# Expert down products in full fp32 with output dims on partitions, turned to slot rows during the next expert

## The edit

- The down product is turned round: the raw fp32 weights are the stationary operand, and the hidden values (fp32, unsplit, all six blocks kept) the moving one, 260 columns wide. Dims 0 to 127 of the output take six matmuls, dims 128 to 191 six more, whose even and odd hidden blocks go to the lower and the upper 64 partitions of one bank.
- ScalarE copies both results to SBUF. In the next expert, after the third of its twelve gate and up products, TensorE turns them back to slot rows: three transposes of 128 columns and three matmuls by `fold`, two stacked 64x64 identities, which also add the two halves. ScalarE scales them there, behind the third gate activation.
- The rounding and splitting of the hidden values and of the down weights is gone, on ScalarE and VectorE. `ids` has four buffers in place of two, so that the add reads it directly, and the loop body covers four experts.
- The token list's parts start at the third product in place of the first; the first quarter of the later gate and up weights is rounded ahead of the down copies. The load of the next down weights waits for the down products in place of a split.

```diff
 IDMID = 1040
+TURN_BACK_AT, SCALE_AT, LIST_AT = 3, 2, 2
...
-        raw, hi, lo = ([(t[f"gu_{kind}{q}"], t[f"d_{kind}{q}"]) for q in range(2)] for kind in ("raw", "hi", "lo"))
-        ids_out = [sb(f"ids_out{p}", [SLOTP, 3], U32) for p in range(2)]
+        raw, hi, lo = ([t[f"gu_{kind}{q}"] for q in range(2)] for kind in ("raw", "hi", "lo"))
+        d_raw = [t[f"d_raw{q}"] for q in range(2)]
...
-        hid = [sb(f"hid{p}", [128, CAP]) for p in range(2)]
-        hid_hi = sb("hid_hi", [128, FET, CAP], FP32R)
-        hid_lo = sb("hid_lo", [128, FET, CAP], FP32R)
+        hid = sb("hid", [128, FET, CAP])
+        y_main = sb("y_main", [128, CAP])
+        y_tail = sb("y_tail", [128, CAP])
         y = [sb(f"y{p}", [SLOTP, 3, D]) for p in range(2)]
         gate_b, up_b = bank[0:2], bank[2:4]
         x_b = [b[:, 0:CAP] for b in bank[4:6]]
-        down_b = [bank[6][:, 0:D], bank[7][:, 0:D], bank[4][:, 0:D]]
+        main_b, tail_b = bank[6][:, 0:CAP], bank[7][:, 0:CAP]
+        y_b = [bank[6][:, 0:D], bank[6][:, 256:256 + D], bank[7][:, 0:D]]
...
-            for e in range(2):
+            for e in range(4):
                 body(e, e, 3)
-            with eng.Fori(1, E // 2 - 2) as it:
-                for p in range(2):
-                    body(it * 2 + p, p, 3)
+            with eng.Fori(1, E // 4 - 1) as it:
+                for q in range(4):
+                    body(it * 4 + q, q, 3)
...
                 sp.wait_ge(s("gu_split"), 4 * (e - 2)) if not least(e, 3) else None
-                sp.dma_start(raw[p][0], a["expert_gu"][e]).then_inc(s(f"gu_loaded{p}"), 16)
-                sp.wait_ge(s("d_split"), 2 * (e - 2)) if not least(e, 3) else None
-                sp.dma_start(raw[p][1], a["expert_d"][e]).then_inc(s(f"d_loaded{p}"), 16)
+                sp.dma_start(raw[p], a["expert_gu"][e]).then_inc(s(f"gu_loaded{p}"), 16)
+                sp.wait_ge(s("down_done"), 2 * (e - 1))
+                sp.dma_start(d_raw[p], a["expert_d"][e]).then_inc(s(f"d_loaded{p}"), 16)
...
-                        if two and n_part < len(PARTS):
-                            list_tokens(e + 2, p, PARTS[n_part])
-                            n_part += 1
-
-            def down(e, p, one):
+                        if two and LIST_AT <= n_part < LIST_AT + len(PARTS):
+                            list_tokens(e + 2, p, PARTS[n_part - LIST_AT])
+                        n_part += 1
+                        if n_part == TURN_BACK_AT and not least(e, 1):
+                            turn_back(e - 1)
+
+            def down(e, p):
+                if not least(e, 2):
+                    pe.wait_ge(s(f"d_loaded{p}"), loads_of(e, p) - 16)
                 if not least(e, 1):
-                    pe.wait_ge(s("d_split"), 2 * e)
-                wh, wl = hi[p][1], lo[p][1]
-
-                early, late = range(FET - 2), range(FET - 2, FET)
-                for b, fs in ((0, early), (1, early), (0, late), (1, late), (2, range(FET))):
+                    pe.wait_ge(s("y_ready"), 3 * e)
+                w = d_raw[p]
+                for f in range(FET):
+                    pe.wait_ge(s("hid_ready"), FET * e + f + 1)
+                    last = nc.tensor.matmul(main_b, w[:, f, 0:MAIN], hid[:, f, :], start=(f == 0), stop=(f == FET - 1),
+                                            skip_group_check=True)
+                last.then_inc(s("down_done"), 1)
+                for f in range(FET):
+                    half = f % 2
+                    last = nc.tensor.matmul(tail_b[half * TAIL:(half + 1) * TAIL, :], w[:, f, MAIN:D], hid[:, f, :],
+                                            start=(f < 2), stop=(f >= FET - 2), skip_group_check=True)
+                last.then_inc(s("down_done"), 1)
+
+            def turn_back(e):
+
+                pe.wait_ge(s("y_kept"), 2 * e + 2)
+                for b in range(3):
                     n = THIRDS[b]
                     slots = slice(b * SLOTP, b * SLOTP + n)
-
-                    if fs[0] == 0 and not one:
-                        pe.wait_ge(s("y_ready"), 3 * e - 2 + b)
-                    if b == 2 and one:
-                        pe.wait_ge(s("x_ready"), 2 * e + 4)
-                    for f in fs:
-                        if b == 0:
-                            pe.wait_ge(s("hid_split"), FET * e + f + 1)
-                        for i, (xt, wt) in enumerate(((hid_hi, wh), (hid_hi, wl), (hid_lo, wh))):
-                            last = nc.tensor.matmul(down_b[b][0:n, :], xt[:, f, slots], wt[:, f, :],
-                                                    start=(f == 0 and i == 0), stop=(f == FET - 1 and i == 2),
-                                                    skip_group_check=True)
-                    if fs[-1] == FET - 1:
-                        last.then_inc(s("down_done"), 1)
-
-            def body(e, p, after):
+                    nc.tensor.transpose(y_b[b][0:n, 0:MAIN], y_main[:, slots], ident)
+                    last = nc.tensor.matmul(y_b[b][0:n, MAIN:D], y_tail[:, slots], t["fold"], start=True, stop=True,
+                                            skip_group_check=True)
+                    last.then_inc(s("y_turned"), 1)
+
+            def body(e, q, after):
+                p = q % 2
                 gate_up(e, p, after >= 2)
                 if after:
                     flip_rows(e + 1, 1 - p, e + 1 if after >= 2 else E - 2)
-                down(e, p, after > 0)
+                down(e, p)
 
             flip_rows(0, 0, 0)
             stay_awake(nc, t, bank[7], 6)
             experts(pe, body)
+            stay_awake(nc, t, bank[0], 4)
+            turn_back(E - 1)
 
...
-                if j < 4:
-                    if j == 0:
-                        if not least(e, 2):
-                            act.wait_ge(s(f"gu_loaded{p}"), loads_of(e, p) - 16)
-                            act.wait_ge(s("up_done"), FET * (e - 1))
-                    part = (slice(None), j // 2, j % 2, slice(None))
-                    nc.scalar.activation(hi[p][0][part], raw[p][0][part], ACT.Identity).then_inc(s("gu_rounded"), 1)
-                else:
-                    if j == 4 and not least(e, 2):
-                        act.wait_ge(s(f"d_loaded{p}"), loads_of(e, p) - 16)
-                        act.wait_ge(s("down_done"), 3 * (e - 1))
-                    part = (slice(None), slice((j - 4) * 3, (j - 3) * 3), slice(None))
-                    nc.scalar.activation(hi[p][1][part], raw[p][1][part], ACT.Identity).then_inc(s("d_rounded"), 1)
+                if j == 0 and not least(e, 2):
+                    act.wait_ge(s(f"gu_loaded{p}"), loads_of(e, p) - 16)
+                    act.wait_ge(s("up_done"), FET * (e - 1))
+                part = (slice(None), j // 2, j % 2, slice(None))
+                nc.scalar.activation(hi[p][part], raw[p][part], ACT.Identity).then_inc(s("gu_rounded"), 1)
...
                 act.wait_ge(t["got_in"][p], 24 * (e - p) + 48)
-                if not least(e, 2):
-                    act.wait_ge(s("y_ready"), 3 * e - 3)
-                    act.wait_ge(s(f"added{p}"), 24 * (e - p))
-                nc.scalar.activation(ids_out[p][:, :], ids[p][:, :], ACT.Identity)
                 nc.scalar.activation(score[p][:, :], got[p][:, :, bass.ds(e + SCORE, 1)].rearrange("p b o -> p (b o)"),
                                      ACT.Identity).then_inc(s("score_kept"), 1)
 
-            def body(e, p, after):
+            def keep_y(e):
+
+                act.wait_ge(s("down_done"), 2 * e + 1)
+                if not least(e, 1):
+                    act.wait_ge(s("y_turned"), 3 * e)
+                nc.scalar.activation(y_main[:, :], main_b, ACT.Identity).then_inc(s("y_kept"), 1)
+                act.wait_ge(s("down_done"), 2 * e + 2)
+                nc.scalar.activation(y_tail[:, :], tail_b, ACT.Identity).then_inc(s("y_kept"), 1)
+
+            def scale_y(e, p):
+
+                if not least(e, 2):
+                    act.wait_ge(s(f"added{p}"), 24 * (e - p))
+                act.wait_ge(s("score_kept"), e + 1)
+                for b in range(3):
+                    if b != 1:
+                        act.wait_ge(s("y_turned"), 3 * e + b + 1 + (b == 0))
+                    n = THIRDS[b]
+                    nc.scalar.activation(y[p][0:n, b, :], y_b[b][0:n, :], ACT.Identity,
+                                         scale=score[p][0:n, b:b + 1]).then_inc(s("y_ready"), 1)
+
+            def body(e, q, after):
+                p = q % 2
                 for f in range(FET):
                     n = e * FET + f
                     act.wait_ge(s("gate_done"), n + 1)
                     if not least(n, 2):
                         act.wait_ge(s("hid_ready"), n - 1)
                     nc.scalar.activation(gate[f % 2][:, :], gate_b[f % 2][:, 0:CAP], ACT.Silu).then_inc(s("gate_ready"), 1)
-                    if f > 0:
-                        if f == 1 and not least(e, 1):
-                            act.wait_ge(s("down_done"), 3 * e)
```

(139 more changed lines are left out.)

## The program it belongs to

```python
capacity = math.ceil(n / E * TOP_K)                       # 2080 / 16 * 2 = 260
topk_score, topk_ids = jax.lax.top_k(scores.T, capacity)  # each of 16 experts picks 260 tokens
xg = x[topk_ids]
gate = jax.nn.silu(jnp.einsum('ecd,efd->ecf', xg, Wg))    # 192 -> 768
up = jnp.einsum('ecd,efd->ecf', xg, Wu)
out = jnp.einsum('ecf,edf->ecd', gate * up, Wd)           # 768 -> 192
out = out * topk_score[..., None]
y = jnp.zeros((n, d), x.dtype).at[topk_ids.reshape(-1)].add(out.reshape(-1, d))
```

## Where the time went without the edit

| | before |
|---|---|
| median of 3 runs | 617.35 us (617.26 to 619.77) |
| profiled execution | 617.84 us, its span 616.0 us |
| TensorE matmul busy | 567.8 us (92%) |
| VectorE busy | 414.6 us (67%) |
| ScalarE busy | 331.8 us (54%) |
| GpSimd busy | 335.5 us (54%) |
| GpSimd adds to the output, L1495 | 48, 114.0 us, mean 2376 ns |
| GpSimd gathers, L901 | 48, 88.4 us, mean 1841 ns |
| share of the chain that ended last: GpSimd, issue | 19%, 13% |

### One profiled run, no edit

The page is one execution under the profiler, slowest core; times in us unless marked ns, Lnnn a source line. Parts: engine busy times, 40 slices in busy tenths (PEclk is TensorE's granted clock), DMA queues, the critical chain, the costliest instruction groups (busy, mean ns, idle before and its releaser), DMA issues. The chain is left out here.

```text
span 616.0 us, 12854 instructions
## 1 busy us (share of the span) xinstructions
PE 567.8 (92%) x4582; PEld 490.8 (80%) x4582; DVE 414.6 (67%) x816; ACT 331.8 (54%) x793; POOL 335.5 (54%) x197
## 2 busy tenths in 40 slices
PE   4999979999999999998999799999999999999980
PEld 4988745777777776576889779999999999999970
DVE  2344465777777777396666518888888888888830
ACT  4566226445454444376333236777776666777630
POOL 3666152234432380243222624888888888888644
PEclk9999989999999999999999989999999999999995
DMA  7439400000000000002401144667666666666211
GB/s 264 138 135 282 185 1 1 1 2 2 0 0 0 0 0 2 0 1 54 110 22 28 36 162 152 183 166 192 183 176 177 174 173 173 175 176 174 36 17 14
DMA packets 47822, 58.00 MB, mean 94 GB/s; under 512 B 31532, under 2 KB 40172, under 8 KB 45740
## 3 DMA queue, kind: packets, MB, share of 16 engines
q1 hardware_dynamic: 13484, 49.57, 23.8%
q0 software_dynamic: 34304, 7.99, 9.6%
HBM read 50.23 MB, written 7.06 MB: 93 GB/s over the span
## 5 line engine op out<-in xcount | busy, mean ns | idle before, releaser
L1495 POOL DMA_INDIRECT y_out<-f_y,f_ids_out x48 | 114.0, 2376 | 28.6 <-issue 16.0
L901 POOL DMA_INDIRECT got<-table,ids x48 | 88.4, 1841 | 33.0 <-issue 16.9
L345 POOL TENSOR_TENSOR b_kblk<-b_kT,s_headmask 96x1536 f32<-96x1536 f32 x15 | 41.7, 2781 | 86.5 <-ACT b_kT L518 86.5
L1308 PE MATMUL psum<-d_hi,f_hid_hi 128*87 128x192 f32 (+1 forms) x288 | 73.3, 254 | 0.0
L1308 PE MATMUL psum<-d_lo,f_hid_hi 128*87 128x192 f32 (+1 forms) x288 | 72.5, 252 | 0.0
L1308 PE MATMUL psum<-d_hi,f_hid_lo 128*87 128x192 f32 (+1 forms) x288 | 72.3, 251 | 0.0
L1282 PE MATMUL psum<-f_x_hi,gu_hi 128*128 128x260 f32 x192 | 64.4, 335 | 0.9 <-ACT f_gate L1374 0.7
L1432 DVE TENSOR_TENSOR gu_lo<-gu_raw,gu_hi 128x768 fp32r<-128x768 f32 x60 | 56.2, 957 | 5.6 <-ACT gu_hi L1338 5.0
L1453 DVE TENSOR_TENSOR f_hid<-f_gate,psum 128x260 f32<-128x260 f32 x96 | 40.5, 424 | 28.6 <-PE psum L1282 23.2
L1338 ACT ACTIVATE gu_hi<-gu_raw 128x768 fp32r<-128x768 f32 x60 | 50.2, 837 | 17.5 <-PE psum L1308 17.5
L1282 PE MATMUL psum<-f_x_lo,gu_hi 128*128 128x260 f32 x192 | 54.5, 284 | 0.0
(11 more groups left out here) (183 smaller groups left out, 1580.4 us busy)
## 6 DMA issues: line engine op xcount, KB each, us to landing
gu_raw<-expert_gu_in SPq DMA_DIRECT2D x16, 1536.0 KB, 8.3
d_raw<-expert_d_in SPq DMA_DIRECT2D x16, 576.0 KB, 6.7
a_raw<-patches_in SPq DMA_DIRECT2D x16, 512.0 KB, 4.1
table<-rows SPq DMA_DIRECT2D x3, 680.0 KB
y_out<-d_base SPq DMA_DIRECT2D x20, 78.0 KB
a_tok_w<-tok_w_in SPq DMA_DIRECT2D x1, 768.0 KB, 4.5
got<-table,ids POOLq DMA_INDIRECT x48
y_out<-f_y,f_ids_out POOLq DMA_INDIRECT x48, 6.7
```

Of the source, the lines that this page charges most:

```text
L345: eng.tensor_tensor(kblk[par][:, m, :, 0:HH * PATCHES].rearrange("p b (h k) -> p b h k", h=HH), kT[:, m, :, 1:SEQ].unsqueeze(2).broadcast_ ...
L901: nc.gpsimd.indirect_dma_start(out=t["got"][p][0:n, b, :], out_offset=None, in_=table, in_offset=bass.IndirectOffsetOnAxis(ap=t["ids"][p][ ...
L1308: last = nc.tensor.matmul(down_b[b][0:n, :], xt[:, f, slots], wt[:, f, :], start=(f == 0 and i == 0), stop=(f == FET - 1 and i == 2), skip ...
L1495: nc.gpsimd.indirect_dma_start(out=out, out_offset=bass.IndirectOffsetOnAxis(ap=ids_out[p][0:n, b:b + 1], axis=0), in_=y[p][0:n, b, :], in ...
```

## Expected

GpSimd and TensorE were taken to bound the expert stage almost equally, at 14.8 us an expert. Some 12 steady rounds, each 0.9 us shorter, give 11 us; later output costs about 1 us: 607 us, range 598 to 615.

## Measured

New time over old: 1.0462, so slower.

| | before | after |
|---|---|---|
| median | 617.88 us (617.26 to 619.77, 4 runs) | 653.38 us (642.14 to 658.23, 4 runs) |
| profiled execution, its span | 617.84, 616.0 us | 655.34, 653.5 us |
| TensorE matmul busy | 567.8 us | 579.9 us |
| VectorE busy | 414.6 us | 361.2 us |
| ScalarE busy | 331.8 us | 289.9 us |

The change is slower: ratio 1.0462, 95% interval 1.0328 to 1.0596. Executions of the changed kernel spread over 16 us, those of the kernel before over 2.5 us. So the traced rounds are longer than those of a middling execution.

The account below looks back on a forecast made before the run.

Parts of the forecast that it names:

- Step 1: On TensorE, 54 down matmuls (4.84 us) give way to 2.7 us plus about 0.5 us turning back, saving some 1.6 us an expert.
- Step 2: On GpSimd, less VectorE work cuts the stretching from 2.4 to about 1.45 us, and the round to 13.85 us.
- The 2.4 us of disturbance: Stretching of GpSimd's round by VectorE before the change; free of it the round would be some 12.4 us.
- Step 3: Behind the last down product, the first add and the turn, copies and scaling come later, costing about 1 us.
- The 12.8 us given as floor between adds: On GpSimd, an add waits for the last to land; at the tail two adds start 12.8 us apart.
- The way to the other side that was named: One-hot block and splits stretch gathers and adds as before, GpSimd stays at 14.8 us: 619 us; slower overall had chance 0.08.

## Review

### Why the prediction was wrong

The prediction was 607 us, from a TensorE saving and a GpSimd that would be disturbed less. The kernel took 653.38 us in the median of four executions; the two shorter ones, 642.14 and 651.41 us, are some 29 us above the kernel before, and the comparisons here go by them.

**Main cause.** The down result is turned back and scaled only in the middle of the next expert. That makes the add late, and GpSimd, which works in order, has this add ahead of the gather for the rows needed next; the late transfers then share the DMA engines with the weight loads, and TensorE waits for its rows. In a traced round the gather went out 9.4 us behind its ids; in the kernel before it was 1.9 us (ids at 448.30, gather at 450.17). With the turning and scaling put right behind the down products, and all else of the change kept, the kernel took 622.07 us, about 25 us less than the changed kernel, and the delay was 1.6 us.

**What makes the lateness so dear.** The weight loads go out right behind the down products, and the traces show two ways in which they meet the late transfers. In one they fall on the late gather. So it is in the changed kernel's rounds from 402 to 434 us, where the parts of a gather took 6.2 to 9.9 us to land and the rounds 15.4 and 16.4 us, and all along in an execution of 637.01 us of the kernel with the ids copied for the add, where no landing of an add between 420 and 570 us was longer than 7.7 us. In the other they fall on the third add, and as an add also waits until the one before has landed, the landing then sets the round. The third add took 11.07 us from its start to its landing; in the round of 17.06 us, 1.0 us lies between landing and next add, 5.0 us between the first and the third add, and 11.1 us in that landing. The rows of that add had been scaled 6.7 us before it began, so in such a round the landing holds it and no longer the scaling. The kernel with half of its down product left out shows the same loop, with landings of up to 13.9 us. Both the lateness and the loads are needed. With the loads cut to a small slice, and the turning back as late as in the changed kernel, the longest landing fell from 12.8 to 8.0 us and the kernel took 623.09 us. With the late turning undone and the loads in full it took the 622.07 us. The two are no sum: each of these cures alone brings back about 24 of the 29 us. The kernel before, with its loads delayed so that they met the adds, took only 620.82 us, as its gathers went out in time; but its landings grew to 9.2 us at most, and what 11 us would cost there isn't shown. That a transfer shares its DMA engines with the others in flight is also in the Trainium skill, "DMA: Bandwidth & Descriptors", section "Queues, rings and completion order": each engine takes its queue rows in turn, a packet at a time. The landings here agree, 11.07 us beside the loads, 7.8 us without them.

**Step 1, TensorE saves 1.6 us an expert: wrong in sign.** The prediction took an fp32 matmul of 260 columns to cost 0.22 us, from eight records in 1.95 us. Those eight records were four matmuls: the source issues four there, and each fp32 matmul leaves two records. Its cost is 0.47 us (six in 2.83 us), 3.9 times the 0.12 us between fp32r matmuls of the same width. "FP8 and Floating Point Precision" in the Trainium skill, section "TensorE Precision Notes", gives true fp32 four passes, and the trace agrees. With 4.28 us for the down products and 0.8 us for turning back, against 4.84 us, TensorE's work grew by about 0.2 us an expert. That is the smaller part of the loss: with the loads cut away the kernel ran at TensorE's pace, 15.0 us a round against 14.8, and took 5 us more than before. Leaving out half of the down product left the time at 651.87 us: TensorE waited for rows instead, and part of the saving was lost to a lower clock (granted 0.89 over 420 to 570 us), so that run alone wouldn't settle it; the 622.07 us with all of TensorE's work in place do.

**Step 2, VectorE disturbs GpSimd less, 0.95 us a round: right in direction, and worth nothing.** The 2.4 us of disturbance that it started from isn't added up from its rows, which show 1.5 us of it, on the third gather. The six indirect DMAs of a round took 11.6 us of GpSimd (2.12, 2.28, 3.17, 1.31, 1.29 and 1.43), against 13.0 us before. Part of that is only that the third gather had moved away from VectorE's one-hot block: with the turning put right behind the down products that gather took 2.94 us again, and the six 12.5 us. GpSimd spent the difference, and more, waiting 4 us for a landing.

**Step 3, the late output costs about 1 us once, at the end: this is the step that decided.** The prediction saw that the add comes later, and charged it only behind the last expert. It is paid in every round, through the order gather, add, gather, add of one engine. The 12.8 us given as floor between adds was read at the tail, where no weight load runs; beside the loads the same path took 17.06 us. The way to the other side that was named, GpSimd staying at 14.8 us for 619 us, wasn't the one that came.

**VectorE's wait for a landed add**, new with the four ids buffers, idles it 2.6 us a round. In the traced round TensorE didn't wait for it: VectorE was through with ids and hidden values at 506.65, and TensorE waited for gathered rows until 506.88. With the ids copied, so that this wait is gone, the two shorter executions took 637.01 and 638.99 us. So it isn't the main cause, but a part of up to some 10 us isn't excluded.

**A second price of waiting is the clock.** TensorE's granted clock was 1.00 over 420 to 570 us before and 0.97 after. In the kernel with the gather ahead of the late add, a wait of 1.8 us for rows was followed by 4 us at 0.60, mostly at the lower level of 1.2 GHz and then back at 2.4 GHz. With half of the down product left out, a wait of 3.51 us was followed by a stretch at 0.51, and the three main down matmuls in it took 2.88 us, what six take at the full clock. "TensorE: Matmul & The Clock Gate" in the Trainium skill, "Part 1", says that idleness throttles and activity releases; these stretches agree. Not every wait is followed by a fall: in the changed kernel the six main down matmuls took 4.51 us at 0.62 behind a wait of 2.59 us, and 2.83 us at 1.00 behind one of 2.55 us. How much of the 29 us is clock was not separated.

**What stays open.** The kernel with the gather first took 631.54 us, not 622. Its one round of 18.1 us is some 3 us of this, and where the rest goes, and whether the flip that frees the row buffer or the loads matter more in that round, wasn't tried. Nor was it tried what sets the spread of the changed kernel's runs, 642 to 658 us, and which of the two ways of meeting the loads each of them took.

### What to carry to other kernels

Where an in-order queue alternates two kinds of transfer, delaying the input of one can delay the other too, every round: follow the queue's order through one whole round before calling a delay hidden. A landing time read where the DMA engines are quiet is no floor for a stretch in which bulk loads run. Before a cost is read from a row's count, hold the count against the matmuls that the source issues: here one fp32 matmul left two records, and the cost was half of the truth.

### What the runs showed of the hardware

- The tail products, 64 output partitions wide, even and odd hidden blocks to different halves of one bank, took 1.53 us for six, against 2.83 us for six of 128: neighbours seem to run side by side, which was not tested otherwise. "TensorEngine Tiling (Array Packing)" in the Trainium skill, section "When to Use Tiling", has a 64-wide stationary operand as a case for two-fold column tiling; the trace agrees in the factor, 1.85.
- An indirect DMA costs GpSimd more beside VectorE work on SBUF: a third gather took 2.95 us beside the one-hot block and 1.43 us away from it; the third add 3.17 us beside it (VectorE's one-hot block ran from 510.53 to 512.85) and 2.45 us at the tail. For the add, whose start also met the weight loads, the two weren't parted.
- The loads' 2.1 MB, issued in the same microsecond as an add, stretched its landing by 3.3 us (11.07 against 7.8 us); issued 1.4 to 1.9 us ahead of it, in the kernel before with its loads delayed, the landings were at most 9.2 us.
